# Two sequences through a scan layer and two attention layers on eight cores: a new order of steps and PSUM banks, 56 warm-up products in place of 64, and the exponential table loaded ahead of the waits

## The chip, the cores and the metric

The kernel runs on one Trainium2 chip, as the same program on all 8 cores. Each core gets two of the 16 sequences and all the weights, and no core waits for another. The time is the device time of one execution in microseconds, that of the slowest of the eight cores; lower is better.

## The reference

Two sequences of 512 tokens by 128 features on each core, all in float32. One state-space (SSD) layer, then two layers of local attention and a gated MLP, then a last layer norm with what the SSD layer left. Cut to what matters here (the names are the reference's; the layer norms between the parts are left out):

```
dt = softplus(x @ W[dt]);  B, C = x @ W[B], x @ W[C];  L = exp(segsum(-exp(A_log) * dt))
y  = (C B^T * L) (x*dt)  + C (state of the chunks before)  + x*D
for layer in 0, 1:
    q, k, v = split(shift_token(x) @ wqkv)          # 8 heads of 64
    q, k = rotary(l2norm(q) * qs), rotary(l2norm(k) * ks)
    x = x + softmax(8 q k^T, windows of 64 and the one before) @ v @ wo
    a, g = split(layernorm(shift_token(x)) @ w1 + b1);   x = x + (a * gelu(g)) @ w2 + b2
```

## The kernel before

The tokens of a sequence are the 128 partitions of four blocks, m = 0 to 3; two blocks are a half, h = 0 or 1. The work is cut into 966 named steps, each of one engine, on one piece: `(name, sequence z, layer, piece)`. `STEPS` lists them, and the table `ORDER` sets one order for all of them. Each engine walks through this one order and issues the steps that are its own, so both the order within an engine and which of two ready steps comes first are written out by hand in the table. Between engines stand semaphore waits alone.

The steps the text speaks of. TensorE (PE): `turn_xn` (L793) turns the normed input, `ssd_tok` (L801) and `ssd_bc` (L809) are the projections of the SSD layer, `ssd_seg` (L826 to L829) sums the decays, `ssd_g` (L816) is C B^T, `ssd_y` (L836, L839) the product within the chunk and the states, `ssd_off` (L847) the part of the earlier state; `turn_x` (L694) turns the layer's input, `proj` and `proj_v` (L611 to L613) project to q, k and v in three products each; `turn_q`, `turn_k` (L764), `scores` (a mask product L860 and 16 pieces L868), `turn_p` (L875), `pv` (L889), `wo` (L898); in the MLP `x_turn` (L703), `turn_h` (L713), `turn_hn` (L719), `up` (L731 to L733, three per half layer) and `down` (L742). ScalarE (ACT) copies tiles out of PSUM with one helper (L909): `k_evac` writes kT, `q_evac` qT, `o_evac` oT, `p_evac` probsT, `x_lo` hM. It computes `exp` (L1084), `gelu` (L992), `rinv` (a logarithm and an exponential, L1007 and L1008), `seg_exp` (L1073), and `square` (L1000). VectorE (DVE) does the rotary products (`rope`, L1288 and L1289), the maxima (`smax`, L1354), gates, statistics and residual sums, and once the tables `tabs` (L1146, L1149). GpSimd (POOL) scales q, k and the probabilities (`p_norm`, L1448), takes powers for the layer norms, and makes the low halves of the weights (`w_lo`) and `bd` (L1455, L1456).

ScalarE holds one set of function tables at a time. GELU is in another set than exponential and logarithm. Where GELU comes after the others, the load of its table (L992) is put in by the compiler; for the way back the kernel loads by hand, in a helper that each exponential step calls behind its own waits:

```
def exponentials():
    nonlocal gelu_loaded
    if gelu_loaded:
        nc.scalar.preload_act_table_set("natural_log_exp_and_others")
    gelu_loaded = False
```

PSUM has eight banks of 512 columns. The table `BANKS` gives each of the 271 PSUM tiles, in the order in which TensorE writes them, its bank; `free` waits for the reader of the tile that had the bank before. `WARM_UPS` names TensorE steps ahead of which products of zeros are issued, into the bank of that step's own tile (`warm_up`, L618, 512 columns each). There are 64 of them: 15 ahead of the first step, 25 until the second attention block of sequence 0, 6 in the last attention blocks of sequence 1, and 18 in the last half of the last MLP. They compute nothing.

Of the kernel before, what the change touches and what calls it, by code (L numbers as in the profile page):

```python
# [133 lines left out]
def ssd_steps(z, h):  # L134
# [25 lines left out]
    26, 27, 29, 30, 28, 31, 16, 38, 39, 65, 66, 17, 40, 44, 32, 35, 33, 36, 41, 67, 42, 20, 43, 45, 34, 46, 71, 47,  # L160
    21, 18, 19, 68, 37, 48, 92, 93, 49, 50, 119, 51, 53, 22, 120, 69, 95, 94, 72, 73, 52, 121, 74, 98, 99, 70, 125,
    126, 0, 1, 54, 55, 24, 76, 100, 2, 101, 75, 56, 3, 25, 57, 58, 127, 102, 77, 122, 78, 128, 129, 104, 79, 97, 59,
    60, 105, 96, 123, 80, 61, 81, 103, 82, 83, 107, 106, 62, 63, 84, 85, 108, 109, 626, 627, 124, 131, 86, 87, 4, 5,
    110, 628, 111, 130, 629, 633, 630, 88, 112, 89, 90, 631, 132, 134, 665, 637, 645, 649, 634, 639, 666, 646, 641,
    650, 638, 644, 667, 653, 668, 672, 113, 114, 635, 632, 642, 661, 662, 655, 669, 654, 647, 651, 636, 643, 648,
    657, 676, 677, 652, 658, 659, 640, 696, 670, 115, 663, 688, 664, 146, 6, 133, 116, 148, 673, 697, 147, 135, 678,
    149, 686, 687, 684, 117, 685, 150, 689, 152, 151, 674, 671, 711, 692, 680, 681, 675, 153, 712, 682, 690, 136,
    161, 162, 154, 156, 703, 713, 137, 714, 155, 693, 698, 660, 656, 679, 694, 704, 8, 138, 705, 718, 157, 715, 700,
    691, 706, 719, 701, 163, 164, 139, 140, 167, 724, 695, 141, 158, 722, 179, 707, 159, 730, 165, 166, 708, 168,
    180, 702, 160, 716, 142, 143, 181, 144, 731, 171, 174, 709, 726, 169, 170, 175, 172, 720, 734, 750, 710, 197,  # L170
    723, 182, 176, 173, 183, 732, 717, 751, 735, 177, 198, 178, 721, 727, 10, 746, 184, 738, 12, 185, 740, 752, 753,
    186, 189, 699, 725, 757, 192, 190, 739, 683, 729, 728, 742, 754, 758, 748, 736, 199, 733, 200, 187, 188, 194,
    755, 191, 434, 203, 773, 749, 435, 436, 438, 439, 777, 763, 743, 769, 747, 193, 195, 204, 737, 770, 218, 744,
    440, 441, 201, 759, 14, 774, 765, 196, 219, 778, 207, 7, 442, 443, 202, 771, 775, 205, 210, 756, 206, 220, 772,
    211, 444, 224, 221, 745, 208, 761, 212, 222, 213, 225, 445, 448, 451, 23, 762, 446, 449, 447, 450, 452, 453,
    233, 235, 234, 214, 766, 437, 223, 228, 9, 760, 11, 767, 209, 226, 227, 454, 13, 15, 215, 216, 790, 455, 230,
    776, 217, 239, 796, 781, 229, 236, 237, 238, 231, 232, 797, 798, 783, 779, 791, 243, 240, 456, 241, 242, 768,
    741, 458, 788, 799, 803, 815, 800, 457, 780, 819, 789, 460, 785, 801, 461, 782, 804, 246, 462, 786, 248, 247,
    249, 251, 805, 252, 253, 254, 787, 802, 463, 250, 464, 465, 244, 809, 792, 257, 794, 466, 467, 811, 261, 262,
    807, 470, 816, 468, 795, 245, 255, 263, 793, 256, 817, 473, 478, 469, 806, 818, 471, 474, 472, 764, 475, 812,  # L180
    258, 820, 269, 476, 264, 831, 459, 480, 477, 259, 813, 260, 823, 833, 479, 832, 482, 271, 835, 808, 834, 483,
    484, 825, 265, 266, 272, 267, 270, 275, 290, 836, 276, 485, 824, 273, 784, 268, 486, 837, 838, 842, 277, 487,
    827, 274, 839, 278, 282, 821, 846, 488, 489, 492, 283, 279, 840, 843, 844, 490, 493, 284, 495, 285, 858, 848,
    280, 491, 496, 494, 291, 497, 281, 286, 828, 822, 829, 854, 850, 859, 860, 287, 855, 292, 841, 851, 481, 845,
    862, 863, 288, 856, 289, 498, 293, 857, 500, 852, 501, 810, 868, 866, 873, 499, 294, 847, 867, 502, 504, 881,
    882, 296, 297, 870, 505, 506, 883, 507, 305, 307, 298, 864, 306, 508, 874, 509, 295, 884, 885, 888, 889, 64,
    826, 300, 861, 301, 308, 849, 814, 510, 299, 875, 886, 871, 511, 302, 311, 309, 890, 900, 904, 312, 876, 512,
    830, 513, 865, 887, 303, 892, 514, 517, 515, 518, 503, 516, 519, 313, 872, 310, 323, 304, 869, 879, 318, 314,
    894, 520, 521, 315, 893, 853, 320, 877, 899, 891, 896, 908, 319, 316, 321, 901, 878, 880, 920, 902, 905, 325,
    921, 326, 897, 898, 910, 91, 912, 324, 329, 330, 322, 341, 342, 327, 328, 903, 336, 913, 333, 909, 317, 343,  # L190
# [8 lines left out]
    952, 570, 579, 408, 413, 954, 547, 404, 409, 571, 415, 416, 580, 410, 411, 414, 572, 581, 582, 583, 417, 419,  # L199
    420, 418, 412, 423, 584, 585, 421, 586, 588, 426, 591, 427, 422, 587, 428, 429, 589, 424, 425, 590, 592, 593,  # L200
    430, 594, 595, 431, 432, 433, 600, 601, 596, 602, 604, 605, 597, 606, 598, 607, 608, 609, 610, 611, 614, 617,
    612, 613, 145, 573, 603, 615, 618, 616, 619, 620, 621, 622, 623, 624, 599, 625,
]


# [1290 lines left out]
```

## Time and profile before

| what | value |
|---|---|
| median of 3 runs | 231.54 us (230.99 to 232.22) |
| the profiled execution | 231.07 us |
| its span on the slowest core (core 3) | 229.3 us |
| spans of the eight cores | 227.7 to 229.3 us |
| TensorE busy | 216.3 us |
| ScalarE busy | 176.3 us |
| VectorE busy | 172.1 us |
| GpSimd busy | 145.6 us |
| mean granted TensorE clock, by core | 0.983 to 0.998 |

The span is the time from the first to the last instruction of a core; the profiled execution's own time is 1.8 us more. Busy is the time in which an engine had at least one instruction under way, warm-ups included.

### The profile page before, as it was taken

How to read it: one execution, taken by the hardware profiler on the slowest of the kernel's cores; microseconds unless marked ns; L12 is line 12 of the kernel's file. 1: busy time of each engine (PE TensorE's matmuls, PEld its weight loads, DVE VectorE, ACT ScalarE, POOL GpSimd, SP SyncE). 2: the span in 40 equal slices, each digit the busy share in tenths (PEclk: the TensorE clock that was granted, in tenths of full speed). 3: DMA queues.
4: the chain of work that ended last, by engine and by line, in shares of the span. 5: the costliest groups of instructions: out<-in, count | busy, mean ns of one | idle time of the engine just before them, and what ended most of it. 6: DMA issues, size and time to landing. Idle time of an engine off the chain costs nothing.

```text
span 229.3 us, 6214 instructions; the slowest of 8 cores (227.7 to 229.3 us)
## 1 busy us (share of the span) xinstructions
PE 216.3 (94%) x2077; PEld 171.7 (75%) x2077; DVE 172.1 (75%) x481; ACT 176.3 (77%) x546; POOL 145.6 (63%) x156
## 2 busy tenths in 40 slices
PE   8999999999999999999999999999999999798770
PEld 2687656677878888879878878988888988578360
DVE  5968999999988986796498698467785755734534
ACT  2467445798899999969998899899999887794220
POOL 0515357979799999796748559949497564430501
PEclk9979999999999999999999999999999999999996
DMA  5781032310021002010010022010210000100000
GB/s 148 254 237 39 3 114 66 75 25 0 4 50 46 3 0 58 15 27 0 3 26 23 3 49 68 8 44 23 50 24 3 0 6 1 47 24 3 23 0 23
DMA packets 7649, 9.25 MB, mean 40 GB/s; under 512 B 776, under 2 KB 5442, under 8 KB 7618
## 3 DMA queue, kind: packets, MB, share of 16 engines
q1 hardware_dynamic: 7460, 8.79, 14.4%
q8 instruction: 17, 0.28, 0.5%
q14 instruction: 14, 0.11, 0.2%
q10 hardware_dynamic: 158, 0.07, 0.1%
HBM read 4.66 MB, written 0.52 MB: 23 GB/s over the span
## 4 chain that ended last, share of the span: by engine, by line
PE 79%; DVE 9%; issue 6%; POOL 2%; ACT 2%; POOLq 0%; DVEq 0%; ACTq 0%
PE shared L868 12%; PE shared L889 7%; PE shared L764 6%; PE shared L898 6%; PE shared L875 6%; PE shared L618 5%; PE shared L611 5%; PE shared L612 5%; PE shared L613 5%; PE shared L742 4%; PE shared L860 3%; PE shared L731 2%; PE shared L732 2%; PE shared L733 2%; DVE stats L1193 1%
## 5 line engine op out<-in xcount | busy, mean ns | idle before, releaser
L1084 ACT ACTIVATE probs<-shared,nmx 128x128 f32<-128x128 f32 x128 | 45.7, 379 | 5.0 <-DVE nmx L1354 4.9
L1448 POOL TENSOR_TENSOR probs<-probs,rl 128x512 f32<-128x512 f32 x32 | 33.8, 1058 | 23.8 <-DVE rl L1361 21.3
L1442 POOL TENSOR_TENSOR rot<-rot,rs 128x512 f32<-128x512 f32 x32 | 41.3, 1293 | 1.5 <-DVE rs L1289 1.5
L1466 POOL TENSOR_TENSOR rot<-rot,rnorm 128x512 f32<-128x512 f32 x32 | 33.5, 1052 | 5.7 <-ACT rnorm L1008 5.0
L868 PE MATMUL shared<-kT,qT 64*64 64x128 f32 x512 | 34.9, 275 | 0.0
L868 PEld LDWEIGHTS shared<-kT,qT 64*64 64x64 f32 x512 | 27.2, 132 | 8.1 <-issue 8.1
L1084 ACT ACTIVATION_READ_ACCUMULATOR probs<-shared,nmx 128x1 f32 x128 | 27.9, 218 | 0.0
L1288 DVE TENSOR_TENSOR rot<-shared,tab_c 128x512 f32<-128x512 f32 x32 | 21.8, 681 | 4.8 <-ACT sq L1000 4.0
L1407 POOL TENSOR_TENSOR rstd<-veps,minus_half 128x2 f32<-128x2 f32 x12 | 8.4, 701 | 26.5 <-DVE veps L1198 26.3
L611 PE MATMUL shared<-wqkv_hi,hT_hi 128*128 128x512 f32 x48 | 22.6, 470 | 0.1
L618 PE MATMUL shared<-zeros_h 128*128 128x512 bf16 x64 | 21.2, 437 | 1.4 <-DVE zeros_h L1371 1.0
L1354 DVE TENSOR_REDUCE nmx<-shared 128x4 f32<-128x512 f32 x32 | 21.8, 680 | 0.4 <-PE shared L868 0.3
L1000 ACT ACTIVATE sq<-shared 128x512 f32<-128x512 f32 x32 | 19.0, 600 | 4.0 <-PE shared L613 2.9
L1289 DVE TENSOR_TENSOR rs<-shared,tab_s 128x512 f32<-128x512 f32 x32 | 21.7, 680 | 0.0
L1261 DVE SCALAR_TENSOR_TENSOR uT<-shared,pars,gates 128x256 f32<-128x256 f32 (+1 forms) x24 | 11.1, 479 | 12.2 <-ACT gates L992 12.1
L875 PE MATMUL shared<-cst,probs 128*128 128x128 f32 x128 | 19.4, 276 | 0.2 <-POOL probs L1448 0.2
L1297 DVE TENSOR_REDUCE ss<-sq 128x16 f32<-128x1024 f32 x16 | 19.3, 1206 | 0.0
L909 ACT ACTIVATE probsT<-shared 128x512 f32<-128x512 f32 x32 | 18.9, 608 | 0.0
L612 PE MATMUL shared<-wqkv_lo,hT_hi 128*128 128x512 f32 x48 | 18.9, 395 | 0.0
L613 PE MATMUL shared<-wqkv_hi,hT_lo 128*128 128x512 f32 x48 | 18.9, 394 | 0.0
L764 PE MATMUL shared<-cst,rot 128*128 128x128 f32 x128 | 18.9, 275 | 0.0
L898 PE MATMUL shared<-wo_s,oT 128*128 128x128 f32 x128 | 17.0, 275 | 0.0
(160 smaller groups left out, 546.1 us busy)
## 6 DMA issues: line engine op xcount, KB each, us to landing
v_even<-v_odd SPq DMA_DIRECT2D x28, 128.0 KB, 2.3
wqkv_s<-in_L_ffn_wqkv_dram SPq DMA_DIRECT2D x2, 768.0 KB, 5.1
w_s<-in_L_ffn_w_dram SPq DMA_DIRECT2D x2, 341.0 KB
xin<-in_L_attn_x_dram SPq DMA_DIRECT2D x2, 256.0 KB, 4.9
ropes<-const_dram SPq DMA_DIRECT2D x1, 512.0 KB, 3.9
wo_s<-in_L_ffn_wo_dram SPq DMA_DIRECT2D x2, 256.0 KB, 5.6
out_dram<-xnew SPq DMA_DIRECT2D x4, 128.0 KB, 1.9
cst<-const_dram SPq DMA_DIRECT2D x2, 192.0 KB, 4.5
```

The lines of the kernel that those rows point to most:

```text
L611: mm(to, hT_hi[z][:, of], w_hi, start=True, stop=False)
L612: mm(to, hT_hi[z][:, of], w_lo, start=False, stop=False)
L613: return mm(to, hT_lo[z][:, of], w_hi, start=False, stop=True)
L618: mm(to, zeros_h[:, 0, :], zeros_h[:, :, :].to_broadcast([P, 4, P]), start=True, stop=True)
L764: last = turn(to[:, c * P:(c + 1) * P], rot[:, n % 2, a, c * P:(c + 1) * P], ident)
L868: last = mm(to[WIN * b:WIN * (b + 1), h * P:(h + 1) * P], qT[z][r:r + DH, h, lo:lo + WIN], keys, start=False, stop=h == 3, skip_group_chec ...
L875: last = turn(to[:, h * P:(h + 1) * P], probs[:, (n - 1) % 2, h, :], ident)
L898: last = mm(to[:, 0:D], oT[:, c, :], wo_s[:, layer, c, :], start=c == 0, stop=c == 3)
L1084: last = activation(probs[:, (n - 1) % 2, h, :], bank("scores", z, layer, arg)[:, h * P:(h + 1) * P], ACT.Exp, bias=nmx[:, (n - 1) % 2, h: ...
L1442: g.tensor_tensor(rot[:, slot, a, :], rot[:, slot, a, :], rs[:, slot, a, :], ALU.add).then_inc(s_rope_add, 1)
L1448: g.tensor_tensor(pair, pair, rl[:, (n - 1) % 2, :].unsqueeze(2).to_broadcast([P, 4, P]), ALU.mult).then_inc(s_p_norm, 1)
L1466: g.tensor_tensor(x, x, scale, ALU.mult).then_inc(s_qk_scale, 1)
```

## The change

It changes three things and no arithmetic.

1. `ORDER` is another order of the same 966 steps, and `BANKS` another choice of banks for the 271 tiles.
2. `WARM_UPS` goes from 64 products to 56: 16 ahead of the first step, 18 in the head and the first projections, one ahead of the third `up` of the second last half MLP, 21 in the last one.
3. In `rinv`, `seg_exp` and `exp` the call of `exponentials()` stands ahead of the step's waits and no longer behind them. The number of table loads is the same, six by hand and seven for GELU.

```diff
 ORDER = [
-    26, 27, 29, 30, 28, 31, 16, 38, 39, 65, 66, 17, 40, 44, 32, 35, 33, 36, 41, 67, 42, 20, 43, 45, 34, 46, 71, 47,
...
+    26, 27, 29, 30, 16, 28, 38, 39, 31, 65, 66, 17, 40, 67, 44, 71, 20, 21, 32, 45, 41, 72, 18, 46, 42, 43, 47, 73,
...
 BANKS = [
-    0, 1, 2, 3, 0, 2, 3, 0, 1, 2, 3, 1, 4, 5, 3, 1, 3, 0, 5, 1, 5, 3, 0, 1, 4, 0, 1, 4, 3, 0, 5, 3, 1, 2, 4, 5, 6,
...
+    0, 1, 2, 3, 0, 2, 3, 0, 2, 1, 0, 1, 0, 2, 3, 1, 0, 1, 3, 0, 2, 0, 1, 3, 4, 0, 2, 3, 0, 5, 6, 2, 7, 6, 1, 3, 6,
...
 WARM_UPS = {
-    ("wx_turn", 0, 0, 0): 15, ("turn_xn", 0, 0, 0): 1, ("ssd_tok", 0, 0, 0): 1, ("turn_xn", 1, 0, 0): 1,
-    ("ssd_g", 0, 0, 1): 2, ("ssd_bc", 1, 0, 1): 2, ("ssd_seg", 1, 0, 0): 1, ("ssd_off", 0, 0, 1): 1,
-    ("ssd_g", 1, 0, 1): 2, ("proj", 0, 0, (0, 0)): 3, ("proj", 0, 0, (0, 1)): 2, ("turn_x", 0, 0, 1): 1,
-    ("proj", 0, 0, (1, 0)): 1, ("proj", 0, 0, (1, 1)): 1, ("proj_v", 0, 0, 1): 1, ("proj_v", 0, 0, 3): 2,
-    ("turn_k", 0, 0, 0): 1, ("scores", 0, 0, (0, 0)): 1, ("proj", 0, 0, (3, 1)): 1, ("x_turn", 1, 1, 0): 1,
-    ("scores", 1, 1, (3, 0)): 1, ("turn_p", 1, 1, (2, 1)): 2, ("up", 1, 1, (0, 0)): 2, ("turn_h", 1, 1, 1): 3,
-    ("turn_hn", 1, 1, 1): 13, ("down", 1, 1, 1): 2}
+    ("wx_turn", 0, 0, 0): 16, ("turn_xn", 0, 0, 0): 1, ("turn_xn", 0, 0, 1): 1, ("ssd_off", 0, 0, 0): 1,
+    ("ssd_off", 0, 0, 1): 2, ("par_turn", 0, 0, 0): 3, ("ssd_tok", 1, 0, 1): 1, ("ssd_seg", 1, 0, 0): 1,
+    ("proj", 0, 0, (0, 0)): 1, ("proj", 0, 0, (0, 1)): 1, ("proj", 0, 0, (1, 0)): 1, ("turn_x", 0, 0, 1): 1,
+    ("ssd_seg", 1, 0, 1): 2, ("proj", 0, 0, (2, 0)): 1, ("ssd_off", 1, 0, 0): 1, ("up", 1, 1, (0, 2)): 1,
+    ("x_turn", 1, 1, 1): 3, ("turn_h", 1, 1, 1): 4, ("turn_hn", 1, 1, 1): 12, ("up", 1, 1, (1, 0)): 1,
+    ("down", 1, 1, 1): 1}
...
                     elif name == "exp":
+                        exponentials()
                         act.wait_ge(s_smax, count.nth("smax", n))
                         act.wait_ge(s_turn_p, count.nth("turn_p", n - 2))
                         act.wait_ge(s_p_rl, count.nth("p_rl", n - 2))
-                        exponentials()
```

What moves is seen at three places. In what follows an instruction's line in the changed kernel is one less than in the kernel before.

First, TensorE in the SSD layer, from the first `ssd_g` (C B^T) to the first `ssd_y` of sequence 0. Before:

```order
L816 MATMUL shared<-CT,BT 128x128 x2
L826 MATMUL shared<-adt,cst 128x2
L827 MATMUL shared<-adt,ones 128x2
L828 MATMUL shared<-masks_h,ident_h 128x256
L829 MATMUL shared<-R,cst 128x256
L793 MATMUL shared<-cst,xn 128x128 x2
L809 MATMUL shared<-y,wx_bc 128x256
L801 MATMUL shared<-wx_tok,y 128x65 x4
L836 MATMUL shared<-xn,R 128x128 x2
L839 MATMUL shared<-xn,Bd 64x128 x2
```

And in the changed kernel:

```order
L815 MATMUL shared<-CT,BT 128x128 x2
L825 MATMUL shared<-adt,cst 128x2
L826 MATMUL shared<-adt,ones 128x2
L827 MATMUL shared<-masks_h,ident_h 128x256
L828 MATMUL shared<-R,cst 128x256
L825 MATMUL shared<-adt,cst 128x2
L826 MATMUL shared<-adt,ones 128x2
L827 MATMUL shared<-masks_h,ident_h 128x256
L828 MATMUL shared<-R,cst 128x256
L835 MATMUL shared<-xn,R 128x128 x2
L838 MATMUL shared<-xn,Bd 64x128 x2
```

Between the two stood four steps of sequence 1 (`turn_xn`, `ssd_bc` and two `ssd_tok`); now `ssd_seg` of sequence 0's second half stands there. The first projection is TensorE's 27th step and was its 31st; `ssd_seg (1, 1)`, `ssd_y (1, 0)`, `ssd_off (1, 0)` and `ssd_g (1, 1)` of sequence 1 came ahead of it and now come behind.

Second, ScalarE from the last GELU of sequence 0 in layer 1 to the copies that the last two `scores` of sequence 1 need. Before:

```order
L992 ACTIVATE gates<-shared,pars 85x256
L923 ACT_TABLE_LOAD
L1084 ACTIVATE probs,sums<-shared,nmx 128x128 x4
L909 ACTIVATE kT<-shared 128x4x128
L909 ACTIVATE v_odd<-shared 128x512
L909 ACTIVATE probsT<-shared 128x512
L1084 ACTIVATE probs,sums<-shared,nmx 128x128 x4
L909 ACTIVATE probsT<-shared 128x512
L981 ACTIVATE hnT<-shared,pars 128x256
L981 ACTIVATE hnT_hi<-shared,pars 128x256
L1084 ACTIVATE probs,sums<-shared,nmx 128x128 x4
L909 ACTIVATE oT<-shared 128x512
```

And in the changed kernel:

```order
L991 ACTIVATE gates<-shared,pars 85x256
L922 ACT_TABLE_LOAD
L1083 ACTIVATE probs,sums<-shared,nmx 128x128 x4
L908 ACTIVATE hM<-shared 64x256
L908 ACTIVATE kT<-shared 128x4x128
L908 ACTIVATE qT<-shared 128x4x128
L908 ACTIVATE v_odd<-shared 128x512 x2
L908 ACTIVATE probsT<-shared 128x512 x2
L1083 ACTIVATE probs,sums<-shared,nmx 128x128 x4
L980 ACTIVATE hnT<-shared,pars 128x256
L980 ACTIVATE hnT_hi<-shared,pars 128x256
L908 ACTIVATE oT<-shared 128x512
```

Four more copies stand between the first and the second group of exponentials. The copy to oT stood behind the third group (`exp` of scores (3, 1)) and now stands ahead of it.

Third, TensorE over the same stretch, up to the mask product of `scores` (3, 0) of sequence 1. Before:

```order
L868 MATMUL shared<-kT,qT 64x128 x8
L764 MATMUL shared<-cst,rot 128x128 x4
L742 MATMUL shared<-w_s,uT 128x128 x6
L713 MATMUL shared<-cst,hM 128x128 x2
L875 MATMUL shared<-cst,probs 128x128 x4
L618 MATMUL shared<-zeros_h 128x512
L860 MATMUL shared<-masks_h,ident_h 128x512
```

And in the changed kernel, from the last `up` product on:

```order
L732 MATMUL shared<-hnT_hi,w_lo 128x256
L897 MATMUL shared<-wo_s,oT 128x128 x4
L763 MATMUL shared<-cst,rot 128x128 x4
L741 MATMUL shared<-w_s,uT 128x128 x6
L702 MATMUL shared<-cst,xres 128x128 x2
L763 MATMUL shared<-cst,rot 128x128 x4
L610 MATMUL shared<-wqkv_hi,hT_hi 128x512
L611 MATMUL shared<-wqkv_lo,hT_hi 128x512
L612 MATMUL shared<-wqkv_hi,hT_lo 128x512
L712 MATMUL shared<-cst,hM 128x128 x2
L874 MATMUL shared<-cst,probs 128x128 x4
L859 MATMUL shared<-masks_h,ident_h 128x512
```

`scores` (2, 1) stood between the last `up` and that stretch and has moved ahead of the `up` steps; a `wo`, a `turn_q`, an `x_turn` and a `proj_v` now stand there, and the warm-up is gone.

## Rows read from the trace of the kernel before

**Rows 1.** The page: engines' busy time, and TensorE's clock in 40 slices.

```profile
PE 216.3 (94%) x2077; PEld 171.7 (75%) x2077; DVE 172.1 (75%) x481; ACT 176.3 (77%) x546; POOL 145.6 (63%) x156
...
PEclk9979999999999999999999999999999999999996
```

**Rows 2.** Busy time by stage (windows), core 3; columns in the first row.

```profile
core 3: us, PE busy (x) PEld busy (x) DVE busy (x) ACT busy (x) POOL busy (x), PEclk, DMA share, GB/s
...
32.00:60.00 28.00, 27.96 (x210) 19.74 (x208) 27.53 (x67) 22.15 (x71) 23.07 (x24) 1.00 0.21 58
60.00:100.00 40.00, 39.92 (x459) 33.44 (x457) 33.82 (x78) 38.35 (x124) 36.82 (x33) 1.00 0.11 25
100.00:140.00 40.00, 39.93 (x423) 34.14 (x418) 31.87 (x75) 36.67 (x109) 27.51 (x29) 1.00 0.11 26
...
192.00:211.00 19.00, 17.07 (x201) 14.32 (x200) 10.04 (x32) 13.84 (x41) 5.54 (x6) 1.00 0.09 23
```

**Rows 3.** Timeline, PE: start us, us, instructions; two groups of warm-ups.

```profile
0.99 6.34 PE L618 MATMUL shared<-zeros_h 128*128 128x512 bf16 x15 [0.99 <-DVE zeros_h L1371]
...
213.44 2.97 PE L618 MATMUL shared<-zeros_h 128*128 128x512 bf16 x13
```

**Rows 4.** Timeline, PE: from turn_xn of sequence 1 to ssd_y of sequence 0.

```profile
14.45 0.64 PE L793 MATMUL shared<-cst,xn 128*128 128x128 f32 x2
...
15.73 1.70 PE L801 MATMUL shared<-wx_tok,y 128*128 128x65 f32 x8
17.27 0.66 PE L836 MATMUL shared<-xn,R 128*128 128x128 f32 x4
```

**Rows 5.** Timeline, POOL: bd, which that ssd_y waits for.

```profile
15.56 0.40 POOL L1456 TENSOR_TENSOR Bd<-tok,wdt 128x128 f32<-128x128 f32 x1
```

**Rows 6.** Windows of PE alone, 14 to 15 us: busy, clock, DMA share, GB/s.

```profile
14.00:15.00 1.00, 1.00 (x5) 0.50 0.91 233
```

**Rows 7.** Timeline, PE: the first product of a projection on core 3.

```profile
31.33 0.58 PE L611 MATMUL shared<-wqkv_hi,hT_hi 128*128 128x512 f32 x1
```

**Rows 8.** The same on core 2.

```profile
30.13 0.58 PE L611 MATMUL shared<-wqkv_hi,hT_hi 128*128 128x512 f32 x1
```

**Rows 9.** Timeline of ACT and PE, 192 to 198 us, around a table load.

```profile
192.13 0.47 ACT L992 ACTIVATE gates<-shared,pars 85x256 f32<-85x256 f32 x1
...
193.13 0.66 PE L764 MATMUL shared<-cst,rot 128*128 128x128 f32 x4
...
193.62 1.50 PE L742 MATMUL shared<-w_s,uT 128*128 128x128 f32 x12
193.96 1.28 ACT L923 ACT_TABLE_LOAD   x1 [1.36 <-DVE nmx L1354]
...
194.96 0.38 PE L713 MATMUL shared<-cst,hM 128*128 128x128 f32 x2
...
195.25 0.37 ACT L1084 ACTIVATE probs<-shared,nmx 128x128 f32<-128x128 f32 x1
...
196.65 0.61 ACT L909 ACTIVATE kT<-shared 128x512 f32<-128x512 f32 x1
...
197.40 0.38 PE L860 MATMUL shared<-masks_h,ident_h 128*128 128x512 bf16 x1 [1.37 <-ACT kT L909]
```

**Rows 10.** Groups of ACT (lines): busy us, mean ns, idle before, releasers.

```profile
L923 ACT ACT_TABLE_LOAD x6 | 7.7, 1283 | 1.6 <-DVE nmx L1354 1.4 <-DVE ssc L1298 0.2
```

**Rows 11.** Timeline of ACT and PE, 202 to 219 us.

```profile
202.62 0.32 PE L889 MATMUL shared<-probsT,v_odd 128*64 128x64 f32 x4
...
202.73 0.37 ACT L1084 ACTIVATE probs<-shared,nmx 128x128 f32<-128x128 f32 x1
...
204.10 0.63 ACT L909 ACTIVATE oT<-shared 128x512 f32<-128x512 f32 x1
...
210.33 1.06 PE L898 MATMUL shared<-wo_s,oT 128*128 128x128 f32 x8
...
218.46 0.36 PE L731 MATMUL shared<-hnT_hi,w_hi 128*128 128x256 f32 x1 [1.67 <-DVE hnT_lo L1174]
```

More of the change, by code:

```diff
@@ L1067, in section @@
                     elif name == "seg_exp":
+                        exponentials()
                         act.wait_ge(s_ssd_seg, count.after("ssd_seg", z, 0, arg))
                         of, seg = slice(HB * arg, HB * (arg + 1)), bank("ssd_seg", z, 0, arg)
-                        exponentials()
                         activation(E[z][:, of, :], seg[:, 0:HT].rearrange("p (m l) -> p m l", m=HB), ACT.Exp)
@@ L1076, in section @@
                     elif name == "exp":
+                        exponentials()
                         act.wait_ge(s_smax, count.nth("smax", n))
@@ L1081, in section @@
                         act.wait_ge(s_p_rl, count.nth("p_rl", n - 2))
-                        exponentials()
                         for h in range(4):
```

98 rows, old and new, of tables (BANKS, ORDER) are left out of this document.

## The prediction

> **What bounds the kernel.** I read the page first. TensorE is busy 216.3 of 229.3 us, against 176.3 for ScalarE and 172.1 for VectorE, and its clock is at the full 2.4 GHz but for the head and the very end [rows 1]. So the span is TensorE's work, plus the places where it waits, fills in zeros or runs at half clock. The windows say where these are. From 32 to 140 us it is idle 0.04 + 0.08 + 0.07 us [rows 2]: nothing is to be won from waits there. But the first of these stages holds most of the warm-ups ahead of projections, which pass for busy, and VectorE is busy 27.53 of its 28.00 us; and ScalarE has only 1.65 us to spare in 60 to 100 and 3.33 in 100 to 140 [rows 2]. A new order has little room there before another engine sets the pace. From 192 to 211 TensorE is idle 1.93 us [rows 2], most of it in one wait of 1.37 us [rows 9]. Behind 211 comes one chain with no other work beside it, the last half MLP and the last norm.
>
> **The size of a warm-up.** In a row of thirteen one takes 2.97 / 13 = 0.23 us; the first fifteen take 6.34 / 15 = 0.42 us [rows 3]. Away from the first group I use 0.23.
>
> **The change, part by part.**
>
> *First group, 15 to 16.* It ends 0.42 us later. The turn of the normed input that follows would not have started before its own input was there, so I put 0.2 us of it on the path (from 0 to 0.42).
>
> *Head.* The path to the first projection goes through the SSD steps of sequence 0. `bd` is done at 15.56 + 0.40 = 15.96, yet `ssd_y` starts at 17.27, because TensorE is still in steps of sequence 1, which run from 14.45 on [rows 4, 5]. They now come later, so 1.3 us goes here. Two things give part of it back: `tabs` now stands between `mt` and the first `y_skip` on VectorE, and the two `w_lo` stand on GpSimd ahead of the power that the norm of y needs, and behind a second `bd`. On the other hand `decay` and `par_copy` leave the place between `y_skip` and `y_off`. I expect the first projection some 3 us ahead of 31.33 us [rows 7]. That is not a gain of 3 us: four steps of sequence 1 that were done by then are now done afterwards, on an engine that is full. In that stretch each of the four takes about as much as `ssd_y`, whose first half row is 0.66 us [rows 4], or somewhat more, so 2.6 to 4 us moves behind. I count 0. The bounds are a gain of 1.5 and a loss of 1.5 us, the distance to 3 us on either side.
>
> *Warm-ups among the first projections, 14 to 8.* Six fewer at 0.23 are 1.4 us. They stood where TensorE was waiting for a bank or for its input to come round from VectorE. If the new order has other products ready there, all 1.4 is won; if not, the six only turn into waits, and the gain is 0. I take the full 1.4, because the deferred SSD steps of sequence 1 are exactly such filling work.
>
> *Body, 60 to 185 us.* The steps are the same, TensorE has no idle time to give back [rows 2], and no warm-ups stood there. Nothing can be won. What can be lost is what ScalarE lacks in slack: see the rivals. I take 0 (to a loss of 5).
>
> *Last attention blocks of sequence 1.* TensorE waited 1.37 us ahead of the mask product of `scores` (3, 0), for `k_evac` [rows 9]. That copy ran at 196.65, behind a group of exponentials that began at 195.25, behind a table load that began at 193.96, and that load had itself stood 1.36 us behind the wait for the maximum of `scores` (2, 1) [rows 9]. In the new order these scores are made before the `up` steps, so their maximum is there long before; ScalarE goes from the last GELU (0.47) to the load (1.28), the exponentials (1.40 from 195.25 to 196.65), hM (about 0.4), kT (0.61) and qT (0.6): 4.8 us. TensorE has in that time a `wo` (1.06), two turns of q and k (0.49 each, from 193.13 to 193.62), a `down` (1.34, from 193.62 to 194.96), a `proj_v` (about 0.9), and `x_turn`, `turn_h`, `turn_p` (together about 0.9): 5.2 us [rows 9, 11]. So the wait of 1.4 us goes, with 0.4 to spare, and the four warm-ups there go for 0.9.
>
> *The table load ahead of the waits.* There are six such loads of 1283 ns, and before all six ScalarE idled 1.6 us in sum, 1.4 at one of them, the one just told [rows 10]. Moved ahead of its wait, that load would run from 192.60, the end of the last GELU (192.13 + 0.47), to 193.88, and the exponentials would start at 193.96 and not at 195.25: 1.28 us. This is the same 1.37 us wait again, and it cannot be won twice: the new order already takes the wait away. In the new order no maximum is late behind a GELU as far as I can see. So on its own the edit is worth 0 here, up to 0.5 us where a load still meets a wait. The load is hidden or not by what stands behind it; where it stands on a path ScalarE pays 1.28 as before.
>
> The Trainium skill ("ScalarE: Activation LUTs", What ACT_TABLE_LOAD costs) gives each switch a drain beside the load, about 2.66 us in all. By it the load moved ahead of its wait would be worth up to 2.7 us in place of 1.28, and the sum 1.4 us lower, 226.9 us. The trace disagrees, and I give this no chance of its own: that load starts 0.02 us behind the maximum it waited for and the exponential follows 0.01 us behind it.
>
> *From the last `scores` to the last `wo`.* The second group of exponentials there started at 202.73, and the copy to oT at 204.10 came behind it [rows 11]. Now the copy comes first. It needs `pv` (2), which ended at 202.62 + 0.32 = 202.94 [rows 11], so the exponentials start at 202.94 + 0.63 = 203.57, 0.84 us later. The 0.63 no longer stands between them and GELU, so what follows is 0.2 to 0.3 us later. I take a loss of 0.3, from 0 to 0.9.
>
> *The last half MLP.* Three warm-ups more ahead of `x_turn`, one more ahead of `turn_h`, one fewer ahead of `turn_hn`, one ahead of `up`, where TensorE waits 1.67 us anyway [rows 11], and one fewer ahead of `down`. I cost them at nothing: the chain runs through VectorE, GpSimd and ScalarE, and the waits cover them. Without that cover the three ahead of `x_turn` would cost 0.7 us.
>
> **Sum.** +0.2 + 0 - 1.4 + 0 - (1.4 + 0.9) - 0 + 0.3 + 0 = -3.2 us. Against the profiled execution's own 231.07 us that is 227.9. The median of the runs is 231.54, 0.5 above it, so for the median I forecast 228.3 us.
>
> **Rivals.**
>
> *The warm-ups only covered waits.* Then the 1.4 among the projections and the 0.9 late turn into idle time: 228.3 + 2.3 = 230.6 us. For it: VectorE is busy 27.53 of 28.00 us there [rows 2], and each rotary product is its work. Against it: 3 us of other products are now left to fill with.
>
> *ScalarE sets the pace in the body (slower).* Place: 60 to 140 us. ScalarE is busy 75.02 of 80.00 us [rows 2] and takes its steps strictly in order, so a step that waits holds all that stands behind it. It may stand waiting 4.98 us in all before the stage must grow. If the new order makes it wait for 10 us, the stage grows by 5, giving 233.3 us. It decides from 4.98 + 3.2 + 1.2 = 9.4 us of waiting on. For it: in the new order copies stand closer behind the products they wait for at several places (`o_evac` ahead of `exp`). Against it: the order before was as crowded and lost 0.15 us of TensorE in 80.
>
> *The chain through the head counts after all.* If the first projection comes 3 us earlier and VectorE, the other full engine of the next stage, starts its rotary products earlier too, and the core that now drops to half clock in the head does not, another 1.0 to 1.5 us each way goes: 228.3 - 2.3 = 226.0 us. For it: the clock was at its lower level of 1.2 GHz at 14 to 15 us, with TensorE busy all the time [rows 6], and the first projection was at 31.33 on that core, at 30.13 on one that kept its full clock [rows 7, 8].
>
> *Fewer warm-ups, lower clock.* With 12 fewer between the first group and the last half MLP, the clock could fall once more. One such drop cost 31.33 - 30.13 = 1.2 us [rows 7, 8]. That gives 228.3 + 1.2 = 229.5 us. The Trainium skill ("TensorE: Matmul & The Clock Gate", What's actually happening) says that the throttled clock is the default and that activity releases it, which speaks against taking warm-ups out. The trace agrees only in part: the drop came while TensorE was busy 1.00 of 1.00 us [rows 6].
>
> *The edit of the loads does nothing.* This is within my forecast, at 0.
>
> **How the numbers follow.** The forecast has a chance of 0.45, the covered waits 0.18, ScalarE's pace 0.14, the head 0.15, the clock 0.08. About 0.5% (1.2 us) is what a measurement of this kernel can tell from no change. Faster by more is below 230.4: the forecast, the head and the clock, less 0.02 for their edges, 0.66. Within it: the covered waits and those edges, 0.20. Slower: 0.14. The range goes from 225.8, just under the head's case, to 231.8, above the covered waits with 1.2 us of the body's bound; it leaves out most of the slower case.
>
> **What would show it.** In the profile after: the first product of a projection at 28 to 29 us; TensorE idle in 192 to 211 us down from 1.93 to under 1 us, with no wait for kT of over 0.5 us; 13 table loads as before, and no idle time of ScalarE with a load behind it; the stages from 60 to 185 us with TensorE idle under 0.5 us; from the last `wo` to the end the same 18 us. I am wrong if ScalarE is busy less than 0.9 of the time between 60 and 140 us and TensorE waits for it, if the idle time between 32 and 60 us exceeds 1.5 us, or if `turn_p` (3, 0) of sequence 1 has become the late step.

## The result, and the profile after

| | before | changed |
|---|---|---|
| median | 231.54 us (230.86 to 232.31, 5 runs) | 238.53 us (237.77 to 239.04, 5 runs) |
| ratio to before | | 1.0293 (95%: 1.025 to 1.0336) |
| profiled execution | 231.07 us | 238.13 us |
| its slowest core | core 3, 229.3 us | core 5, 236.3 us |

Here and in the experiments a median is of all executions, while a ratio leaves out those in which the cores of one die ran over 1% longer at a lower clock than the other die's, among them the four of 247 to 255 us in e1 and e5, so a median and its ratio can differ.

The change made the kernel 3% slower. I had forecast 228.3 us, 1.4% faster. The changed kernel's page, the lines that answer to [rows 1]:

```profile
PE 222.4 (94%) x2069; PEld 176.9 (75%) x2069; DVE 174.8 (74%) x481; ACT 176.5 (75%) x546; POOL 145.8 (62%) x156
...
PEclk9955559999999999999999999999999999999998
```

Eight instructions fewer on TensorE, and yet 6.1 us more busy time. The clock row says why: four slices of 5.9 us each, from 11.8 to 35.4 us, stand at 5, half speed. Spans and clocks of its cores:

```profile
core 0: 229.0 us, clock 0.984
core 1: 228.2 us, clock 0.983
core 2: 227.4 us, clock 0.993
...
core 5: 236.3 us, clock 0.946
core 6: 228.6 us, clock 0.983
core 7: 227.5 us, clock 0.993
```

One core of eight is 7.9 us over the middle of the others, and since the time is that of the slowest core, it alone is the result. It is not always core 5: in the five runs 3, 1, 1, 4 and 3 cores of eight took 234.7 us or more, and all others 226.7 to 229.9. So a core either takes some 228 us or some 236. The kernel before isn't free of such cores, but they are rare: in 2 of its 96 executions beside the experiments one core took 233.3 and 234.6 us, at mean clocks of 0.967 and 0.957. Windows of PE alone (busy, clock, DMA share, GB/s), core 5 first, then core 0:

```profile
12.00:13.00 1.00, 1.00 (x8) 0.81 0.96 241
13.00:14.00 1.00, 1.00 (x4) 0.50 1.04 201
20.00:30.00 10.00, 10.00 (x33) 0.50 0.01 2
30.00:36.00 6.00, 6.00 (x21) 0.50 0.00 0
36.00:37.00 1.00, 1.00 (x5) 0.75 0.00 0
37.00:38.00 1.00, 1.00 (x6) 1.00 0.03 8
```

```profile
12.00:13.00 1.00, 1.00 (x8) 1.00 1.07 276
13.00:14.00 1.00, 1.00 (x6) 0.66 0.97 288
14.00:16.00 2.00, 2.00 (x9) 0.50 0.89 234
16.00:17.00 1.00, 1.00 (x6) 0.63 0.84 234
17.00:18.00 1.00, 1.00 (x8) 1.00 0.75 243
```

Cores 0 and 4 fell to the level of 1.2 GHz at 13 us and were back at 2.4 GHz before 17; core 5 fell a little earlier, at 12.6, and stayed low until 36.5 us. None of the three had a pause there: TensorE is busy 1.00 of every microsecond of it. The five other cores did not fall in the head, and three of them were low for 3.4 us at 217 to 221 us. What half speed does to the same instructions is seen in the timeline of PE, `ssd_y` on core 7 at full clock and then on core 5:

```profile
14.93 0.68 PE L835 MATMUL shared<-xn,R 128*128 128x128 f32 x4 [0.27 <-POOL Bd L1455]
15.54 0.65 PE L838 MATMUL shared<-xn,Bd 128*64 128x128 f32 x4
16.12 0.71 PE L815 MATMUL shared<-CT,BT 64*128 64x128 f32 x4
```

```profile
15.81 1.11 PE L835 MATMUL shared<-xn,R 128*128 128x128 f32 x4
16.85 1.12 PE L838 MATMUL shared<-xn,Bd 128*64 128x128 f32 x4
```

The first product of a projection [rows 7, 8] now starts at 25.53 us on core 7, and on core 5 at 34.74, with the clock back 1.8 us behind it:

```profile
25.53 0.50 PE L610 MATMUL shared<-wqkv_hi,hT_hi 128*128 128x512 f32 x1
```

```profile
34.74 0.99 PE L610 MATMUL shared<-wqkv_hi,hT_hi 128*128 128x512 f32 x1
35.53 0.63 PE L611 MATMUL shared<-wqkv_lo,hT_hi 128*128 128x512 f32 x1
...
36.47 0.60 PE L610 MATMUL shared<-wqkv_hi,hT_hi 128*128 128x512 f32 x1
```

Even a core that kept its clock in the head gained only little. Core 2's span is 227.4 us, against 227.9 on the best clocked core of before (core 1). Its windows, to be held against [rows 2] (columns as there):

```profile
32.00:60.00 28.00, 26.73 (x244) 20.64 (x243) 27.49 (x70) 20.75 (x68) 22.07 (x23) 1.00 0.12 28
60.00:100.00 40.00, 39.41 (x429) 32.66 (x429) 36.22 (x77) 37.87 (x123) 38.88 (x37) 1.00 0.12 27
100.00:140.00 40.00, 40.00 (x421) 34.39 (x419) 28.18 (x67) 37.43 (x114) 24.16 (x23) 1.00 0.13 29
140.00:185.00 45.00, 43.54 (x522) 37.26 (x518) 33.35 (x82) 41.37 (x135) 33.47 (x36) 1.00 0.03 8
185.00:192.00 7.00, 6.39 (x76) 6.12 (x77) 5.30 (x13) 5.52 (x10) 4.17 (x4) 1.00 0.07 21
192.00:211.00 19.00, 17.66 (x194) 14.53 (x192) 10.07 (x35) 13.86 (x43) 5.69 (x8) 1.00 0.16 37
```

TensorE waits 1.27 us in the first stage (0.04 in [rows 2]) and 2.66 us between 60 and 192 (core 1 of before: 0.55), while in the last one it waits 1.34 instead of 1.93. The waits by releaser on that core, 32 to 206 us (columns: us in all, times, longest):

```profile
PE shared L718 <- DVE hn L1210: 2.2, 3, 1.3
PE shared L874 <- POOL probs L1447: 0.8, 2, 0.6
PE shared L835 <- ACT v_odd L908: 0.7, 1, 0.7
PE shared L693 <- DVE xnew L1250: 0.5, 1, 0.5
PE shared L888 <- DMA v_even<-v_odd: 0.5, 1, 0.5
```

The wait for kT [rows 9] is gone. In its place the longest is `turn_hn` for the layer norm's output from VectorE. The group of table loads by hand, against [rows 10], lost its idle time:

```profile
L922 ACT ACT_TABLE_LOAD x6 | 7.7, 1283 | 0.1
```

### The profile page after: what moved, and what is told of

It is laid out like the page before. It is cut to its first block, busy times and chain, and to the rows that moved or that the text cites. A ratio compares the mean times of both kernels' runs of the same rounds, so it can differ in the third digit from the quotient of the medians.

```text
span 236.3 us, 6198 instructions; the slowest of 8 cores (227.4 to 236.3 us)
## 1 busy us (share of the span) xinstructions
PE 222.4 (94%) x2069; PEld 176.9 (75%) x2069; DVE 174.8 (74%) x481; ACT 176.5 (75%) x546; POOL 145.8 (62%) x156
## 4 chain that ended last, share of the span: by engine, by line
PE 57%; POOL 16%; DVE 14%; issue 11%; ACT 1%; POOLq 0%; DVEq 0%
PE shared L867 6%; PE shared L617 5%; PE shared L897 5%; POOL rot L1441 5%; POOL rot L1465 4%; PE shared L888 4%; PE shared L874 4%; POOL probs L1447 4%; PE shared L741 4%; PE shared L763 3%; PE shared L610 2%; PE shared L611 2%; PE shared L612 2%; DVE ss L1296 2%; DVE rs L1288 2%
## 5 line engine op out<-in xcount | busy, mean ns | idle before, releaser
L1083 ACT ACTIVATION_READ_ACCUMULATOR probs<-shared,nmx 128x1 f32 x128 | 28.6, 223 | 0.0
L617 PE MATMUL shared<-zeros_h 128*128 128x512 bf16 x56 | 20.1, 472 | 2.5 <-ACT hnT_hi L980 1.1
L610 PE MATMUL shared<-wqkv_hi,hT_hi 128*128 128x512 f32 x48 | 22.0, 459 | 0.0
L763 PE MATMUL shared<-cst,rot 128*128 128x128 f32 x128 | 18.4, 275 | 0.0
L874 PEld LDWEIGHTS shared<-cst,probs 128*128 128x128 f32 x128 | 14.6, 141 | 3.7 <-issue 1.1
```

What stands on the lines that cost most here:

```text
L610: mm(to, hT_hi[z][:, of], w_hi, start=True, stop=False)
L617: mm(to, zeros_h[:, 0, :], zeros_h[:, :, :].to_broadcast([P, 4, P]), start=True, stop=True)
L763: last = turn(to[:, c * P:(c + 1) * P], rot[:, n % 2, a, c * P:(c + 1) * P], ident)
L874: last = turn(to[:, h * P:(h + 1) * P], probs[:, (n - 1) % 2, h, :], ident)
L1083: last = activation(probs[:, (n - 1) % 2, h, :], bank("scores", z, layer, arg)[:, h * P:(h + 1) * P], ACT.Exp, bias=nmx[:, (n - 1) % 2, h: ...
```

## The experiments

Each ran beside the kernel before on the same chip; ratios are to that, with 95% intervals. "New" is the changed kernel, "old" the one before. Diffs of `WARM_UPS` show the entries that are added, taken out or changed. Where an experiment's table is longer, the lines of its trace are higher by up to 22.

### The three parts, one at a time

**e1_load_only**: the old kernel with the calls ahead of the waits.

```diff
                     elif name == "exp":
+                        exponentials()
                         act.wait_ge(s_smax, count.nth("smax", n))
...
-                        exponentials()
```

> The kernel before with nothing but the three calls of exponentials() moved ahead of the waits. Theory (the loss lies in the clock of the head, on the cores that stay at 1.2 GHz there): no part of that is in this edit, so 231.5 us with at most 0.7 less, since one load of the old order stood 1.36 us behind a wait and the wait for kT of 1.37 us behind it may go; no core over 230 us. Rival (the early load holds ScalarE in the body): slower than before, by 1.3 us for each load that comes on a path, up to 6 of them, 233 to 238 us.

230.01 us, 0.9923 (0.989 to 0.9955). Timeline of ACT on core 0, and of PE, at the place of [rows 9]:

```profile
190.32 0.47 ACT L992 ACTIVATE gates<-shared,pars 85x256 f32<-85x256 f32 x1
190.80 1.28 ACT L923 ACT_TABLE_LOAD   x1
192.17 0.37 ACT L1084 ACTIVATE probs<-shared,nmx 128x128 f32<-128x128 f32 x1
...
193.55 0.61 ACT L909 ACTIVATE kT<-shared 128x512 f32<-128x512 f32 x1
```

```profile
194.31 0.38 PE L860 MATMUL shared<-masks_h,ident_h 128*128 128x512 bf16 x1
```

The load starts with the GELU's end, and the mask product no longer waits for kT. In the old order the calls are worth 0.8%, 1.8 us by the ratio, where I had worked out 1.28 for this use of them.

**e3_old_warm_ups**: the changed kernel with the old table of 64 warm-ups.

```diff
 WARM_UPS = {
-    ("wx_turn", 0, 0, 0): 16, ("turn_xn", 0, 0, 0): 1, ("turn_xn", 0, 0, 1): 1, ("ssd_off", 0, 0, 0): 1,
+    ("wx_turn", 0, 0, 0): 15, ("turn_xn", 0, 0, 0): 1, ("ssd_tok", 0, 0, 0): 1, ("turn_xn", 1, 0, 0): 1,
...
```

> The changed kernel with the old table of 64 warm-ups (the same named steps, in the new order). Theory A (the new order itself leaves too little dense work between 12 and 33 us, and the old table's places do not fit it): still some cores stuck at the lower clock, 236 to 239 us, perhaps fewer of them. Theory B (eight warm-ups fewer are the whole cause): no core stuck, 229 to 231.5 us.

241.11 us, 1.0431 (1.038 to 1.0482): slower still. Cores 0 and 1 were low from 14 to 38 us and spanned 239.2 and 238.9. Core 3 was low from 13.5 to 20.3 and spans 232.5. The number of warm-ups is not what decides. But this run doesn't bring the old cover back either, as a warm-up goes with its step. In the old order the entry for `turn_xn` (1, 0) stood just ahead of the first `ssd_g` (11.95 us on core 3 of before); in the new order that step comes behind `ssd_y`, and on core 0 of e3 there is no product of zeros from 9.0 to 17.9 us.

**e5_new_warm_ups**: the old order and calls with the new table of 56 (the diff of e3 the other way).

> The kernel before (old order, banks and calls) with the new table of 56 warm-ups. Theory A (the order): the old order rises again after a fall even with these, 230 to 232.5 us. Theory B (the eight fewer): cores stuck at the lower clock in the head here too, 236 to 239 us.

233.0 us, 1.0056 (1.0027 to 1.0085). In the head one core fell, core 7 from 13 to 17 us, and rose. So without a product of zeros from 8.1 to 14.7 us the old order had a short fall, where the new order has long ones. The slowest core is another, core 6 with 230.8 us, and it was low late. The timeline of PE there, and its windows:

```profile
195.65 0.38 PE L859 MATMUL shared<-masks_h,ident_h 128*128 128x512 bf16 x1 [1.61 <-ACT kT L908]
```

```profile
196.00:197.00 1.00, 1.00 (x17) 0.80 0.00 0
198.00:206.00 8.00, 8.00 (x66) 0.50 0.11 33
```

It was low for 10.2 us and core 1 for 6.8, where cores 0 and 2 of before were low for 3.4 us from 197 on. The new table has no warm-ups ahead of `scores` (3, 0) and `turn_p` (2, 1), so here TensorE only waits for kT. The half per cent stands beside this late fall; no run puts these warm-ups back one by one.

### Is the fall of the clock the loss?

**e4_head_filled**: new, with nine more warm-ups ahead of six SSD steps of sequence 0, up to the first `ssd_y`.

```diff
+    ("ssd_tok", 0, 0, 0): 1, ("ssd_bc", 0, 0, 1): 1, ("ssd_g", 0, 0, 0): 2,
+    ("ssd_seg", 0, 0, 0): 1, ("ssd_seg", 0, 0, 1): 2, ("ssd_y", 0, 0, 0): 2,
```

> The changed kernel with nine more warm-ups, all ahead of steps that TensorE reaches between 8 and 16 us (ssd_tok, ssd_bc, ssd_g, both ssd_seg and ssd_y of sequence 0). Theory (clock of the head): no core stays at 1.2 GHz from 13 to 36 us; the slowest core has a span of 228 to 229.5 us, the time is 229.5 to 231.5 us. Rival (new waits in the body by ScalarE or VectorE hold the slowest core): still 238 us, or 240 with the nine products added at 0.23.

231.35 us, 0.9992 (0.9972 to 1.0013). No core fell in the head, and the spans are 227.8 to 229.9 us. The clock row:

```profile
PEclk9999999999999999999999999999999999979996
```

Nine products more, and 7.2 us faster than the changed kernel; no core of the ten executions took over 230.3 us. The 7 in the row is a fall of 3.4 us on core 3 from 201 us on. So the loss goes with the long fall in the head, and not with the new waits in the body, which e4 keeps.

**e7_fill_early** and **e8_fill_late** split the nine: four ahead of 13 us, or five from 15 to 20.

```diff
+    ("ssd_tok", 0, 0, 0): 1, ("ssd_bc", 0, 0, 1): 1, ("ssd_g", 0, 0, 0): 2,
```

```diff
+    ("ssd_y", 0, 0, 0): 2, ("ssd_g", 0, 0, 1): 1, ("ssd_tok", 1, 0, 0): 1, ("ssd_bc", 1, 0, 0): 1,
```

> The changed kernel with four more warm-ups only, all reached before 12.5 us, ahead of where the clock fell (ssd_tok 1, ssd_bc 1, ssd_g 2). Theory A (what TensorE does ahead of the fall decides whether it falls): no core stuck, 230 to 231.5 us. Theory B (what decides is whether it can rise again from 14 us on): cores still fall and stay, 236 to 239 us.

> The changed kernel with five more warm-ups only, all behind the place of the fall, between 15 and 20 us (ssd_y 2, ssd_g 1, ssd_tok 1, ssd_bc 1). Theory A: cores fall at 12 to 14 us as before and some stay there, 236 to 239 us, or fewer of them. Theory B: they fall and rise again within about 3 to 7 us, as in the kernel before: slowest core 229 to 231 us, the time 231 to 233 us.

e7: 231.37 us, 1.0002 (0.9987 to 1.0017), no core fell. e8: 233.58 us, 1.0089 (1.0063 to 1.0114); four cores fell, at 11 to 14 us, and all were back by 18.5. With the early four no core fell; with the late five cores fell, and none stayed low for over 6.8 us here or took over 232.0 us in the five executions.

**e15_two_early** keeps only the two ahead of `ssd_g` (0, 0).

```diff
+    ("ssd_g", 0, 0, 0): 2,
```

> The changed kernel with two more warm-ups only, ahead of the first ssd_g. If keeping the clock hangs on the little that stands ahead of 13 us, two may do what four did: 230.5 to 231.5 us, no core below 2.4 GHz in the head. If four are needed, some cores still fall and stay: 236 to 239 us, with fewer cores affected than in the changed kernel.

231.4 us, 0.999 (0.9965 to 1.0016), with one core that fell and rose. But two of ten executions had a core of about 238 us and took 239.78 and 240.73; the median doesn't show them. Two make a long stay rare and don't rule it out.

**e10_old_head_bare** is the opposite test: the old kernel without the 11 warm-ups of its SSD part.

```diff
-    ("wx_turn", 0, 0, 0): 15, ("turn_xn", 0, 0, 0): 1, ("ssd_tok", 0, 0, 0): 1, ("turn_xn", 1, 0, 0): 1,
-    ("ssd_g", 0, 0, 1): 2, ("ssd_bc", 1, 0, 1): 2, ("ssd_seg", 1, 0, 0): 1, ("ssd_off", 0, 0, 1): 1,
-    ("ssd_g", 1, 0, 1): 2, ("proj", 0, 0, (0, 0)): 3, ("proj", 0, 0, (0, 1)): 2, ("turn_x", 0, 0, 1): 1,
+    ("wx_turn", 0, 0, 0): 15,
+    ("proj", 0, 0, (0, 0)): 3, ("proj", 0, 0, (0, 1)): 2, ("turn_x", 0, 0, 1): 1,
```

> The kernel before (old order, banks, calls) without the eleven warm-ups that stand between the first group and the first projection. Theory A (products of zeros are what brings the clock back in the scan layer, in either order): cores of the old order now stay at 1.2 GHz from 13 to over 30 us as well, 236 to 240 us. Theory B (it is the four steps of sequence 1, moved away in the new order, that bring it back): they fall and rise again as before, 230 to 233 us.

235.48 us, 1.0122 (1.0063 to 1.0182). Six of eight cores fell, at times from 10 to 24 us. Five were back after 3 to 7 us; core 5 fell at 24.1 and was back at 34.3, 2.2 us behind its first projection. The longest core of the four executions took 234.9 us. The median lies between what the two theories allowed: the old order falls too once it is bare, mostly for a short time.

### Why does a core stay low?

**e14_steps_back** puts five steps of sequence 1 (two `turn_xn` with their copies, `ssd_bc`, two `ssd_tok`) back between `ssd_seg` (0, 1) and `ssd_y` (0, 0) in the new order.

```diff
 ORDER = [
-    35, 74, 33, 34, 48, 68, 70, 69, 49, 75, 50, 77, 36, 51, 19, 37, 53, 78, 0, 52, 22, 2, 54, 76, 92, 55, 56, 93,
-    94, 80, 79, 81, 57, 1, 95, 58, 3, 98, 99, 82, 59, 60, 83, 100, 119, 120, 24, 121, 122, 61, 97, 101, 96, 102, 62,
+    35, 74, 33, 34, 48, 68, 70, 69, 49, 75, 50, 77, 36, 51, 19, 37, 53, 78, 0, 52, 22, 2, 92, 93, 119, 120, 95, 94,
+    121, 54, 76, 55, 56, 80, 79, 81, 57, 1, 58, 3, 98, 99, 82, 59, 60, 83, 100, 24, 122, 61, 97, 101, 96, 102, 62,
```

Step 54 is `ssd_y` (0, 0); 92, 119, 95, 94 and 121 are the steps put back, 93 and 120 the copies; three of their tiles have another bank, and the warm-up ahead of `ssd_tok` (1, 1) goes with it.

> The changed kernel, its 56 warm-ups kept, with the seven steps of sequence 1 (both turn_xn and their copies, ssd_bc and ssd_tok of the first half, ssd_tok of the second) put back between the second ssd_seg and the first ssd_y of sequence 0, about where the old order had them; three of their tiles get other banks. Theory A (what brings the clock back in the old order is that those denser products stand right behind the fall): cores fall at 12 to 14 us but rise by 18 us, none stays; 230 to 233 us. Theory B (they do not matter, the lack of warm-ups ahead does): cores stay at 1.2 GHz as in the changed kernel, 236 to 239 us. The first projection comes later by the moved 1.5 us in either case on an undisturbed core.

239.93 us (236.27 to 240.94); no ratio, as five of the six executions had several long cores. In the profiled one cores 1 and 3 were low from 14 to 38 us, core 2 from 12.7 to 23 and core 4 from 13.1 to 23.4. Theory A of this run fell: with those steps back, cores still stayed low.

What the five cores that stayed low to the end have in common is where they rose. Core 5 of the changed kernel, cores 0 and 1 of e3 and cores 1 and 3 of e14 rose 1.8 to 2.6 us behind the first product of the projections, products of 512 columns in a row. Each of the five had then been low for 23.9 us, so these cores alone can't tell the place from the length. The last experiment puts such a row earlier. **e16_fill_middle**: new, with six zeros in a row in place of two ahead of `ssd_off` (0, 1).

```diff
-    ("ssd_off", 0, 0, 1): 2,
+    ("ssd_off", 0, 0, 1): 6,
```

> The changed kernel with six products of zeros in a row, in place of two, ahead of ssd_off (0, 1) at about 24.5 us. Theory A (a core that has fallen to 1.2 GHz comes back as soon as a row of 512-column products has run, and until now the first projections were that row): a core still low at 20 us rises at 26 to 30 us and not at 34 to 38; such a core spans 232 to 234.5 us in place of 235 to 237, and the median is 234 to 236 us. Theory B (once low, it comes back only with the projections, whatever is put ahead): cores low at 20 us stay low until 34 to 38 us, spans of 235 to 238 and a median of 238.5 to 240. On a core that keeps its clock the four more cost at most 0.9 us.

236.43 us, 1.021 (1.0156 to 1.0264), just above the 236 that theory A allowed, and under B's 238.5. The profiled execution had one low core, core 4. Its windows of PE and the row of zeros:

```profile
11.00:12.00 1.00, 1.00 (x4) 0.73 0.98 315
12.00:16.00 4.00, 4.00 (x17) 0.50 0.96 248
16.00:28.00 12.00, 12.00 (x39) 0.50 0.11 31
28.00:29.00 1.00, 1.00 (x6) 0.74 0.00 0
29.00:38.00 9.00, 9.00 (x48) 1.00 0.10 16
```

```profile
25.54 2.77 PE L633 MATMUL shared<-zeros_h 128*128 128x512 bf16 x6
28.24 0.83 PE L862 MATMUL shared<-St,CT 64*128 64x128 f32 x4
```

It rose at 28.5 us, 0.2 behind the end of the six, and 5 us ahead of the first projection (33.49). The long cores of the other executions agree: all nine took 233.4 to 235.0 us at mean clocks of 0.960 to 0.966, where the twelve of the changed kernel took 234.7 to 237.2 at 0.941 to 0.958. So theory B fell, and the six in a row are what was changed. That such a row is what raises the clock isn't shown beyond this, as core 3 of e3 and cores 2 and 4 of e14 rose at 20 to 24 us behind two in a row or fewer. Core 4 spans 235.0 us, where A expected at most 234.5: it had fallen at 11.5 already. In the changed kernel core 5 had four such products, of which three in a row, between 27.08 and 29.3 us, and stayed low. Why a fall at 13.3 us ends at 16.7 in the same order, on cores 0 and 4, and one at 12.6 doesn't, and what brought those three cores back at 20 to 24 us, stays open. So does which part of the new order makes long falls more frequent than in the bare old one (e10).

### The other terms

**e6_filled_load_back**: e4 with the calls behind the waits again (the diff of e1 the other way).

> The filled head (new order, nine more warm-ups, 231.35 us) with the three calls put back behind the waits. Theory (in the new order no exponential behind a GELU waits long, the late one has its maximum early): 0 to 0.5 us more, 231.3 to 231.9 us. Rival (the early load is worth as much here as in the old order, where it took 1.5 us off): 232.5 to 233 us.

231.2 us, 1.0007 (0.9994 to 1.0019), against e4's 0.9992 (0.9972 to 1.0013). In the new order the calls are worth nothing that can be told from 0.

**e11_no_proj_warm_ups** and **e12_new_no_proj_warm_ups** take out all warm-ups among the first projections: 14 from e1, 8 from e7.

```diff
-    ("proj", 0, 0, (0, 0)): 3, ("proj", 0, 0, (0, 1)): 2, ("turn_x", 0, 0, 1): 1, ("proj", 0, 0, (1, 0)): 1,
-    ("proj", 0, 0, (1, 1)): 1, ("proj_v", 0, 0, 1): 1, ("proj_v", 0, 0, 3): 2, ("turn_k", 0, 0, 0): 1,
-    ("scores", 0, 0, (0, 0)): 1, ("proj", 0, 0, (3, 1)): 1,
```

> The old order with the early calls (230.0 us) without the fourteen warm-ups from the first projection to the second attention block. If they cost what they take on TensorE: 14 x 0.23 = 3.2 us less, 226.8 us. If they only fill waits for VectorE: no change, 230.0 us. The prediction had taken the first for six of them (1.4 us).

> The new order with the four early warm-ups (231.4 us) without the eight from the first projection on. If they cost what they take: 8 x 0.23 = 1.8 us less, 229.5 us. If they fill waits: 231.4 us. If the clock needs them, 233 us or more with cores at 1.2 GHz behind 27 us.

e11: 229.38 us, 0.9923 (0.9897 to 0.9949), the ratio of e1 to the last digit. e12: 231.68 us, 1.0017 (0.9999 to 1.0036) against e7's 1.0002. In either order they cost and bring nothing that was measured; 14 at 0.23 us would have been 3.2 us, and the eight 1.8.

**e9_load_and_fill** is e1 with three early warm-ups, **e13_tail_filled** is e9 with five more ahead of `up` (1, 0) in the last half MLP.

```diff
+    ("ssd_bc", 0, 0, 1): 1, ("ssd_g", 0, 0, 0): 2,
```

```diff
+    ("up", 1, 1, (1, 0)): 5,
```

> Meant to beat both: the kernel before (old order and banks) with the calls ahead of the waits and three more warm-ups reached before 13 us (ssd_bc 1, ssd_g of the first half 2). Alone the calls gave 230.0 us, with two of eight cores down to 1.2 GHz from 13 to 17 us, each some 1 us longer than the others. Theory: no core falls, all spans 226.2 to 227.5 us, 228.7 to 229.5 us. Rival: the three products stand on the path of the scan layer and cost what the clock gives, 230 us.

> A second try at a version that beats both: old order with the early calls and the three early warm-ups (229.6 us), and five more warm-ups ahead of the first up of the last half MLP, where TensorE waited 1.67 us. In the kernel with the three early ones no core fell in the head, but three of eight were at 1.2 GHz for part of 217 to 221 us and 0.9 to 2.3 us longer than the shortest. Theory: these no longer fall, the spans are 225.9 to 227.0 us, 228.0 to 228.8 us in all. Rival: the five hold up the up products, or the clock falls elsewhere in the tail: 229.6 us or more.

e9: 229.62 us, 0.9942 (0.9923 to 0.9962). No core fell in the head, but three did near the end, core 1 here by the windows of PE:

```profile
216.00:218.00 2.00, 2.00 (x15) 0.76 0.00 0
218.00:220.00 2.00, 1.92 (x7) 0.50 0.00 0
```

Those three span 227.6 to 228.2 us and the others 225.9 to 226.7. e13: 229.61 us, 0.9943 (0.992 to 0.9966): the spans are even, 226.8 to 227.7, but all of them longer, and the median is the same. The time is that of e9: evener cores, and no gain.

The best kernels of the study are e1 and e11, both at 0.992 of before: the old order with only the calls moved.

## Why the prediction was wrong, step by step

*The step that failed is the clock: the sum has no term for it, and the rival "Fewer warm-ups, lower clock" priced it at one short fall.* In its mechanism that rival is what happened. I gave it 0.08 and 1.2 us, "one such drop" by [rows 7, 8]. The drop from 13 to 17 us is indeed of that size: cores 0 and 7 reach the first projection at 26.85 and 25.53 us, 1.3 apart. What I missed is a second length of it. The half clock with a busy engine stood in [rows 6], but on the core that [rows 7] is from it was short, and I took the shown length for the only one. The runs showed falls of 3.4, 6.8, 10.2, 17.1 and 23.9 us. Core 5 was low for 23.9 us, and spans 7.9 us more than the middle of the others: 0.33 us for each microsecond at 1.2 GHz; core 4 in e16, low for 17.1, spans 6.2 us more than the middle of its own others, 0.36.

The Trainium skill ("TensorE: Matmul & The Clock Gate", HAM oscillation — how this bites in real kernels) prices the lower clock at half the time that it lasts, an estimate of 12 us here. The measured third is less. One part of that is in the rows: the small products of the head don't take twice as long. `ssd_y` went from 0.68 to 1.11 us, by 1.6, and 1 - 1/1.6 is 0.39; the rest isn't accounted for.

Besides, I counted where warm-ups had gone in number and not in place. The old kernel had products of zeros ahead of `ssd_tok` (0, 0) and of `turn_xn` (1, 0), which there comes just ahead of the first `ssd_g`. The changed one has none from `turn_xn` (0, 1) to the first `ssd_off`. In e3 the second of them went behind `ssd_y` with its step, and two products ahead of that `ssd_g` made the long fall rare (e15). But the old order without them fell shortly for the most part (e5, e10), so table and order together make the long fall, and which part of the order does isn't shown.

*Head, 0: the path itself was shorter than I said; what it was worth was not measured by itself.* The first projection comes at 25.5 to 26.9 us where the clock holds or falls briefly; I had 28 to 29. Between cores that kept their clock in the head that is 4.6 us earlier (30.13 and 25.53 us), and yet with the fall prevented (e4, e7) the new order takes the time of the old. The rival that wanted the head to count is not borne out.

*Projection warm-ups, -1.4: measured 0 for all of them, to within 1 us* (e11, e12). They covered waits, as the first rival said. Its time of 230.6 us is also near the 231.4 of e4 and e7.

*Body, 0: TensorE waits 2.66 us from 60 to 192 us on core 2 where it waited 0.55.* That is 2.1 us inside my bound of 5, but not by the rival's way: ScalarE is busy 75.30 us from 60 to 140, as before, and most of the waits are for VectorE's `hn` and GpSimd's `probs`. I had looked for slack on one engine alone.

*Last attention blocks, -2.3: the wait for kT went, as said* (-1.4). The stage's idle time fell from 1.93 to 1.34 us and not to under 1, because `turn_hn` and a transfer of v each made TensorE wait there. The late warm-ups, counted at -0.9, weren't tested by themselves; in the old order the new table came with a longer low stretch of the clock at their place (e5). The sum also leaves out that the two ahead of `up` (0, 0) went and one ahead of `up` (0, 2) came.

*The calls, 0 in the new order: nothing else was measured* (e6). On the old order they gave 0.8%, with 1.28 us (0.55%) worked out.

*Last scores to last wo, and the last half MLP:* on core 2 the last `wo` starts at 208.51 us and the end is 18.9 us later. On core 1 of before it starts at 208.91, with 19.0 behind it. This term was small, and nothing here sizes it better.

Set against the sum of -3.2: the 1.4 of the projections did not exist, and the new waits in the body took 2.1. That leaves +0.3 for the new order without a long fall, and e4 measured -0.2 (0.9992). The agreement is in part luck, as the 2.1 is from one core and the late warm-ups stay in at an unmeasured -0.9. Then the clock took 7.2 us, from 231.35 to 238.53.

## What to carry to other kernels

Look at the clock of every core, not at the mean: on eight cores the slowest one is the time, and a long fall on one of them is the whole result. The length of a fall that one trace shows needn't be the only one; price also the longest that fits between the small products and the next large ones. When small products are put in another order, look where the warm-ups go with their steps, and try four wide products of zeros ahead of the stretch: they cost nothing that could be measured here and kept 7 us, while two left 2 of 10 executions at 240. And test an edit of one line (the table load) by itself, since it beat the whole new order.

## What the runs showed of the hardware

- TensorE's clock fell to 1.2 GHz and stayed there for 23.9 us while the engine was busy 1.00 of every microsecond by the records. So in this kernel a TensorE that is busy by the records can still be at the lower level.
- The same program fell on some cores and not on others, and for 3.4 us or for 23.9 in the changed kernel, with 6.8, 10.2 and 17.1 in e3, e14 and e16; which cores these were changed from execution to execution.
- A core that had been low for 17 us rose 0.2 us behind six 128x512 products of zeros in a row; four of them within 2.2 us had not done it on another, and three cores of e3 and e14 rose behind two in a row or fewer.
- The table load took 1283 ns in all kernels, in e1 with the next exponential 0.09 us behind its end (190.80 + 1.28 = 192.08, start at 192.17). The Trainium skill ("ScalarE: Activation LUTs", What ACT_TABLE_LOAD costs) has about 2.66 us with the drain. In e1's trace nothing of such a length stands on either side of the load: the GELU ahead of it ends at 190.79. The interval of e1's gain, 1.0 to 2.5 us, holds the 1.28.
